# Six overwritten bfloat16 products per state-space chunk, and a shifted division of the tropical stage

## The diff under test

In the state-space loop, six products of a 128 x 128 by a 128 x 512 block of the bfloat16 mask are written, in each chunk, to the PSUM bank that the diagonal products then overwrite; the wait for the weighed decay now comes behind them. In the tropical layer, feature 117 of tile 1 goes from VectorE to ScalarE's chain, one feature of tile 3 from GpSimd to VectorE, the base lines of units 1 and 2 go from ScalarE to GpSimd (unit 1 ahead of GpSimd's blending), and the merge of tile 3 moves from the start of unit 2 into unit 1, ahead of its line 6.

```diff
@@ -174,6 +174,7 @@
         conv = conv_x + [conv_bc]
         CONV_ORDER = (2, 0, 1)
         RZ = 5
+        WARM = 6
         yT = lay(3, 2, P, to=0)
         wol_ps = sem("wol_ps"); wol_ready = sem("wol_ready");
         raw_ps = sem("raw_ps"); raw_read = sem("raw_read"); conv_done = sem("conv_done"); silu_done = sem("silu_done")
@@ -304,9 +305,9 @@
         G = arena_gates[2:4] + mask_gates[2:4]
         hull = lay(2, 2, HALF, to=0)
 
-        F1_ACT = 117
-        BASE_ACT = 3
-        KP = 52
+        F1_ACT = 118
+        BASE_ACT = 1
+        KP = 51
         CHAINS = ((0, 0, D), (1, 0, F1_ACT))
         RP = 4
         pool_max = lay(N)
@@ -499,6 +500,12 @@
                     for side in range(2):
                         pool.tensor_scalar(hull[:, u % 2, side, :], acc[:, f, cols], slope[:, side, f, 0:1], offs[:, side, f, 0:1],
                                            ALU.mult, ALU.add).then_inc(base_ready, 1)
+                pool.wait_ge(lines_table, 4)
+                pool.wait_ge(base_ready, 2)
+                pool.wait_ge(chain_ps, CHAIN_STEPS)
+                pool.wait_ge(max_step, DVE_STEPS)
+                pool.wait_ge(chain_act, CHAIN_STEPS - 2)
+                base(1)
                 for u in range(2 * FT - 1):
                     f, cols = u // 2, slice(u % 2 * HALF, (u % 2 + 1) * HALF)
                     t = hull[:, u % 2, 0, :]
@@ -510,7 +517,7 @@
                     pool.tensor_tensor(acc[:, f, cols], t, CL[f][:, cols], ALU.add).then_inc(fused_ready, 1)
                     if u >= BASE_ACT - 2 and u + 2 < 2 * FT:
                         pool.wait_ge(fused_ready, u + 1)
-                        pool.wait_ge(merged, 4)
+                        pool.wait_ge(merged, 4 if u + 2 >= 2 * (FT - 1) else 2)
                         base(u + 2)
                 f, cols = FT - 1, slice(HALF, N)
                 pool.wait_ge(c_read, 4 * FT)
@@ -636,9 +643,11 @@
                         pe.wait_ge(h_ready, c - 1)
                     mm(ps[0:DST, 6 + c % 2, 0:DIN], xs[:, c, DIN:XB], xdd[:, c % 2, :], start=True, stop=True).then_inc(s_ps, 1)
 
-                    pe.wait_ge(M_ready, c + 1)
                     if c >= 2:
                         pe.wait_ge(y_done, c - 1)
+                    for i in range(WARM):
+                        mm(ps[:, 4 + c % 2, :], mask[:, 0, 0:P], mask[:, 0, 0:BLK], start=True, stop=True, skip_group_check=True)
+                    pe.wait_ge(M_ready, c + 1)
                     for h in range(NH):
                         mm(ps[:, 4 + c % 2, h * HD:(h + 1) * HD], EM[:, c % 2, h, :], xdt[:, c % 2, h * HD:(h + 1) * HD],
                            start=True, stop=True, skip_group_check=True)
@@ -1814,10 +1823,10 @@
                 n = 0
                 for u in range(2 * FT):
                     f, cols = u // 2, slice(u % 2 * HALF, (u % 2 + 1) * HALF)
-                    if u == 2:
-                        merge_pool()
                     dve.wait_ge(base_ready, 2 * u + 2)
                     for p in range(1, PP):
+                        if u == 1 and p == 6:
+                            merge_pool()
                         for side, op in enumerate((ALU.max, ALU.min)):
                             dst = hull[:, u % 2, side, :]
                             dve.wait_ge(line_ps, n + 1)
```

## What the kernel has to compute

```python
Y_diag = jnp.einsum('bcln,bcsn,bhcls,bcshp->bclhp', Cc, Bc, Lmat, xdt)
states = jnp.einsum('bcln,bhcl,bclhp->bchpn', Bc, decay_states, xdt)
def step(h, inp):
    s, d = inp
    return (h * d[..., None, None] + s, h)
_, prevs = jax.lax.scan(step, ...)
Y_off = jnp.einsum('bcln,bchpn,bhcl->bclhp', Cc, prevs, jnp.exp(A_cum))
Y = (Y_diag + Y_off + xh * D[:, None]).reshape(Bsz, L, D_INNER)
```

```python
t = jnp.max(xx[:, None, :] + Wt[None, :, :], axis=-1) + bt
z = t[:, :, None]
cvx = jnp.max(z * sl_cvx[None] + of_cvx[None], axis=-1)
ccv = jnp.min(z * sl_ccv[None] + of_ccv[None], axis=-1)
trop = s * cvx + (1.0 - s) * ccv
fused = g * trop + (1.0 - g) * classical
out = fused @ Wd + bd
```

## Baseline

| what | value |
|---|---|
| median of 3 runs (lowest to highest) | 1617.39 us (1609.36 to 1618.37) |
| the profiled execution, and its span | 1607.88 us, 1606.1 us |
| TensorE, VectorE, ScalarE, GpSimd busy, share of the span | 76%, 78%, 65%, 41% |
| granted TensorE clock, in 40 slices of 40 us, tenths | 9987557899799989999699799999999999995566 |
| busy in 200 to 205 us (state-space loop), of 5 us | TensorE 5.00, VectorE 2.47, ScalarE 1.54, GpSimd 1.97 |
| busy in 1480 to 1606 us (hull), of 126 us | TensorE 50.40, VectorE 119.80, ScalarE 107.00, GpSimd 75.01 |

### One profiled run, no edit

One profiled execution on the slowest core, in us unless ns is written; L12 is line 12 of the kernel. 1 busy time (PEld: TensorE's weight loads), 2 busy tenths in 40 slices (PEclk: granted clock), 3 DMA queues, 4 the chain that ended last, 5 costly groups with the idle time before them and its releaser, 6 DMA issues.

```text
span 1606.1 us, 17227 instructions
## 1 busy us (share of the span) xinstructions
PE 1215.9 (76%) x6206; PEld 679.6 (42%) x6206; DVE 1255.7 (78%) x2270; ACT 1037.2 (65%) x1255; POOL 656.8 (41%) x233
## 2 busy tenths in 40 slices
PE   1967997778699969989399677777777799871343
PEld 1544666678577646667255321111211122211222
DVE  4766556789633384447879799999999999997998
ACT  2054223766433323335455489999999999999896
POOL 0002440000000000000000069999999999997675
PEclk9987557899799989999699799999999999995566
DMA  6800000000000000000000052222222222220000
GB/s 247 299 3 13 1 0 27 1 1 1 1 1 1 1 1 1 1 1 1 0 1 1 19 204 89 105 105 105 105 105 105 98 102 95 101 77 0 0 0 27
DMA packets 20327, 82.21 MB, mean 51 GB/s; under 512 B 5397, under 2 KB 9373, under 8 KB 11165
## 3 DMA queue, kind: packets, MB, share of 16 engines
q1 hardware_dynamic: 19665, 76.91, 13.1%
q10 hardware_dynamic: 576, 4.19, 0.7%
HBM read 77.52 MB, written 1.47 MB: 49 GB/s over the span
## 4 chain that ended last, share of the span: by engine, by line
PE 36%; DVE 31%; issue 18%; ACT 12%; DMA 2%; POOL 1%; ACTq 0%; DVEq 0%; POOLq 0%; SPq 0%
DVE mask L1786 15%; ACT ps L1237 7%; PE ps L721 6%; PE ps L761 4%; PE ps L742 4%; PE ps L807 3%; PE ps L816 3%; PE ps L643 2%; PE ps L535 2%; DVE xn L1487 1%; PE ps L554 1%; ACT xn L1112 1%; DVE XT L1491 1%; DMA arena<-in_adjT 1%; PE ps L648 1%
## 5 line engine op out<-in xcount | busy, mean ns | idle before, releaser
L1786 DVE SCALAR_TENSOR_TENSOR mask<-ps,w_Wt,mask 128x1024 f32<-128x1024 f32 x424 | 505.7, 1274 | 1.5 <-PE ps L880 1.5
L1203 ACT ACTIVATE ps<-ps,wstep 128x1024 f32<-128x1024 f32 x486 | 495.5, 1105 | 11.0 <-PE ps L880 8.0
L880 PE MATMUL ps<-arena,seld 96*128 96x512 bf16 x972 | 290.9, 384 | 76.8 <-ACT ps L1203 72.8
L485 POOL TENSOR_SCALAR arena<-arena,w_Wt 128x2048 f32<-128x2048 f32 x51 | 277.1, 5433 | 5.0
L458 POOL PARTITION_ALL_REDUCE arena<-arena x2 | 0.7, 372 | 547.0 <-DVE arena L1434 547.0
L721 PE MATMUL ps<-arena,xn 128*128 128x195 bf16 (+1 forms) x768 | 187.5, 279 | 36.9 <-DVE XT L1491 29.1
L880 PE MATMUL ps<-arena,selx 96*128 96x512 bf16 x544 | 163.4, 384 | 30.1 <-DVE mask L1786 27.0
L880 PEld LDWEIGHTS ps<-arena,seld 96*128 96x128 bf16 x972 | 65.2, 98 | 274.8 <-ACT ps L1203 248.0
L721 PE MATMUL ps<-arena,XT 128*128 128x195 bf16 (+1 forms) x640 | 157.3, 287 | 0.0
L1112 ACT ACTIVATE xn<-arena 128x1024 bf16<-128x1024 f32 (+1 forms) x128 | 118.8, 933 | 58.7 <-PE ps L721 58.4
L1826 DVE TENSOR_TENSOR arena<-arena,ps 128x1024 f32<-128x1024 f32 x112 | 128.5, 1216 | 11.3 <-ACT ps L1237 11.0
(11 more groups left out here) (336 smaller groups left out, 2161.8 us busy)
## 6 DMA issues: line engine op xcount, KB each, us to landing
mask<-dif_dram SPq DMA_DIRECT2D x26, 1024.0 KB, 4.6
xn<-dif_dram SPq DMA_DIRECT2D x13, 1024.0 KB, 4.6
arena<-dif_dram SPq DMA_DIRECT2D x13, 1024.0 KB, 4.6
arena<-in_adjT SPq DMA_DIRECT2D x12, 1024.0 KB, 8.7
arena<-in_adjT ACTq DMA_DIRECT2D x4, 1024.0 KB, 9.4
arena<-arena SPq DMA_DIRECT2D x12, 128.0 KB, 2.5
w_w1e<-in_w1e SPq DMA_DIRECT2D x1, 1024.0 KB
arena<-in_w2e SPq DMA_DIRECT2D x1, 1024.0 KB, 5.3
```

Source lines behind the costliest of these rows:

```text
L485: pool.tensor_scalar(pool_max, pool_max, W["Wt"][:, 3, D - KP + k + 1:D - KP + k + 2], None, ALU.max).then_inc(pool_step_d, 1)
L880: m = mm(ps[:, bank + b, :], sel.broadcast_to([3 * GF, P]), xg[:, g, c * BLK:(c + 1) * BLK], start=start, stop=True, skip_group_check=True)
L1203: A(state, state, ACT.Relu, bias=wstep[:, f, d + 1:d + 2]).then_inc(chain_act, 1)
L1786: V.scalar_tensor_tensor(dst, src, w, dst, ALU.add, ALU.max).then_inc(max_step, 1)
```

## Measured

Run time went down by 1.7%.

The changed kernel takes 1589.67 us (median of 4 runs, 1583.58 to 1592.12), the kernel before 1614.64 us in the same comparison (1609.36 to 1618.37). By the ratio of the two, 0.9832 with a 95% interval of 0.9808 to 0.9856, that is 27 us less, 23 to 31; the medians lie 25 us apart.

What follows compares the result with a forecast made beforehand. TensorE, at granted clock 0.50, was taken to pace the state-space loop. There 18 us saved, up to 5 lost in cold chunks and about 3 given back afterwards made 16 us; with 2.5 us from the tropical layer, 1598 us, range 1584 to 1613.

Steps and rivals of the forecast that it cites:

- the largest term: State-space loop: six wide products raise TensorE's clock within one or two chunks; fourteen chunks save about 1.3 us each, 18 us.
- The size of the chunk and of the cold start: State-space loop: a chunk falls from 5.87 to about 4.6 us; chunks before the clock rises lose up to 5 us.
- The 3 us behind the loop: Products after the state-space loop, which started at half clock before, were to give back about 3 us.
- The merge: Tropical layer: moving the merge was to cost VectorE the same as before.
- The rest of the tropical layer: Hull stage and chains: fewer ScalarE base operations against a later start, net gain 2.5 us.
- two more steps on ScalarE's chain: Tropical layer: two more chain steps on ScalarE were to delay the start by about 2 us.
- the four base lines taken off ScalarE: Hull stage, a stretch ScalarE paces: it loses four base operations of about 1.15 us each; GpSimd has time for them.
- The strongest way to the other side: State-space loop: clock stays at 0.50, sixteen times 2.6 us lost, 41 us, less 2.5, about 1656 us; chance of slower 0.11.

## Looking back

### Why the prediction held, and which of its steps did not

The forecast was 1598 us, range 1584 to 1613; the kernel took 1589.67 us. The forecast added up 18.5 us of gain; the traces show 22.4 behind the start of the loop (18.9 in the loop, 5.0 in the tropical layer, 1.5 lost between them). Two of its terms were too small and one did not come, so that the time came out close is in part luck; the mechanism of the largest term was right.

**Main cause: the clock of TensorE in the state-space loop.** Before, the loop ran at a granted clock of 0.50 (1.2 GHz) throughout, with TensorE busy 5.00 of 5 us and a chunk every 5.87 us. With six wide bfloat16 products per chunk the clock rises to 1.00 (2.4 GHz), behind the first six in the changed kernel, and stays there; the chunk takes about 4.4 us with the products in it, and the loop 78.2 in place of 97.1 us. With the products put alone into the kernel before, the clock rose behind the second six, and the ratio was 0.9883 (19 us less); with the products alone taken out of the change, the profiled loop was back at 0.50 and 97.1 us, and 7 us of gain were left. So the products make about 19 of the 27 us, and the later wait for the weighed decay nothing. The runs that were not profiled agree: their mean granted clock is 0.894 or more with products in every chunk, and 0.878 or less without. The Trainium skill ("TensorE: Matmul & The Clock Gate", section "What's actually happening") has it that the low clock is the default and that activity releases it; the runs with and without the products agree, 1.00 against 0.50 on the same chunks. The busy share of the profile doesn't tell the two apart, 5.00 of 5 us in both.

**The size of the chunk and of the cold start** (the chunks before the clock rises) were set too carefully: about 4.6 us per chunk, and up to 5 us lost in cold chunks, 13 us net for the loop. Measured were 4.38 us, against 5.74 before, as the mean of the 15 distances between one chunk's last product and the next one's, which makes 20.5 us in all. 2.1 us were lost ahead of them, where the first six products ran at half the clock, and 0.5 us won behind them: the 18.9 us. The six products cost 1.30 us at the full clock (from their start to that of the next product), as forecast; but the row that the forecast took this from, four products in 1.26 us, gives 1.9 us in proportion, so that price was not worked out from it.

**The 3 us behind the loop did not come.** The forecast had TensorE's products behind the loop, which started at half the clock before, give back 3 us; it assumed that a clock raised in the loop carries into them. TensorE pauses there for 1.89 us while other engines finish the outputs and their norm, and the window from 235 to 240 us reads 0.50 again; from the end of the loop to the first tropical step the kernel took 1.5 us more than before. What made these 1.5 us is not shown.

**The merge was mis-sized.** The merge is the two VectorE operations that take GpSimd's part of the last tile into the tropical maximum; the forecast said that moving it costs VectorE the same. The two took 5.70 us before and take 2.35 us now. With the merge alone put back they took 5.70 us again and unit 2 began 3.3 us later. Beside them GpSimd's sum of two tensors took 3.21 us, against 2.36 us otherwise: both engines slow down when each reads two tensors from SBUF. The line operations, which read one operand from PSUM, stay at 1.21 us beside the same GpSimd work. The Trainium skill ("SBUF — State Buffer", section "Who interferes with whom") states that a VectorE instruction with two SBUF inputs contends with a GpSimd instruction that reads SBUF; the trace agrees, 2.42 and 3.36 us for merges of 1.22. In the trace before, the two look as if they took turns: the second merge ended at about 1493.6 us, 1.1 us, nearly its own 1.22, behind the end of the GpSimd sum beside it (1492.50 us), and GpSimd's next sum, begun at 1492.58 us, ended 2.2 us, nearly its own 2.36, behind that merge. No run tests this by itself.

**The rest of the tropical layer came as forecast:** two more steps on ScalarE's chain delayed the hull (the lines behind the maximum) by 2.4 us (about 2 expected), and 4.5 us of its first two units are left for the four base lines taken off ScalarE (4 times 1.15 expected); they were not moved alone. With the merge's 3.3 us, and 0.4 us more from unit 2 to the end, the layer gains about 5.0 us by the trace, not 2.5, and 7 us (2 to 12) by the runs without the products.

**The strongest way to the other side**, a clock that stays low for a loss of about 39 us, did not occur in any execution that was profiled with the products.

What stays open: why the clock, with the products in the first two chunks alone, held for some 44 us and then fell while the same chunks ran on. Whether it falls at that place in every execution was not tried, nor how few products per loop would do. Without any products the ten runs spread over 16 us, and only one of them was profiled.

### What to carry to other kernels

A TensorE that the profile shows fully busy can still run at half the clock, as in this loop of float32 products (busy 5.00 of 5 us, granted clock 0.50); read the granted clock by stage before asking which engine sets the pace. Wide products that compute nothing can pay there, if they raise the clock and the next engine in line has room, here VectorE with at most 3.04 of 5 us busy. When an operation of two SBUF tensors on VectorE moves, look at what GpSimd does in the same microseconds: the place alone was worth 3.35 us of 5.70.

### What the runs showed of the hardware that was not expected

- Once raised by two chunks of products, the clock stayed at 1.00 for about 44 us of the loop's own work, which without any products never raised it in a profiled loop of 97.1 us; then it fell with no pause of TensorE over 0.50 us in the chunks before.
- With the clock high and no products, the loop turns from 3.24 us per chunk to VectorE's pace, 3.81 us, in part because its sum of two tensors then meets GpSimd's (1.15 us, 0.43 alone).
- The place at which the clock rises in unchanged code ahead of the loop differs between executions, 138 us in the profile before and 149 us in the profile after, and moves everything behind it by about 5 us.
